# x copied in DRAM to the result's place, and the gated product added to it by GpSimd's stores

## What was changed

The sixteen blocks of x (1 MB each) are copied from DRAM to the output's place in DRAM, one every six quads from quad 57 on. In the last part VectorE writes the product of `gb` and `sl` as float32 into the room that held the partial sum, and no longer adds x. GpSimd issues the store of that room with `accum_op=add` to the output, two quads behind. Loads and stores of x in SyncE's program are gone, and all four parts use three rooms; in the last part a room is reloaded once its adding store has landed.

```diff
 def room(n):
-    m = n - Q_D
-    return m % 3 if part(n) < 3 else m % 2
+    return (n - Q_D) % 3
...
-            xl0 = sbd("xl0", [128, 2048], F32)
...
-        xl = [xl0[:], prev2[:]]
...
+        OUTS = {n: sum(room(a) == room(n) for a in DQ if part(a) == 3 and a <= n) for n in DQ}
...
             if part(a) < 3:
                 e.wait_ge(s_pst[room(a)].h, 16 * STORES[a])
             else:
-                e.wait_ge(s_g.h, 4 * (a - Q_D - 48) + 4)
+                e.wait_ge(s_po[room(a)].h, 16 * OUTS[a])
...
-            def load_x_block(n):
...
-                e.dma_start(xl[m % 2], xb_d[block(n)]).then_inc(s_xl[m % 2].h, 16)
+            def copy_x(i):
+                e.dma_start(out_d[i], xb_d[i]).then_inc(s_xc.h, 16)
...
-            def store_out(n):
-                m = fin(n)
-                e.wait_ge(s_fo.h, 4 * m + 4)
-                e.dma_start(out_d[block(n)], xl[m % 2]).then_inc(s_po[m % 2].h, 16)
...
-                if n - 2 >= Q_D + 48:
-                    store_out(n - 2)
...
-                if kind(n) == "d" and part(n) == 3:
-                    load_x_block(n)
...
+                if X_QUAD <= n < X_QUAD + 96 and (n - X_QUAD) % 6 == 0:
+                    copy_x((n - X_QUAD) // 6)
...
         @blk.gpsimd
...
+            def add_out(n):
+
+                if n < Q_D or part(n) < 3:
+                    return
+                m = fin(n)
+                if m == 0:
+                    e.wait_ge(s_xc.h, 16 * 16)
+                e.wait_ge(s_gm.h, 4 * m + 4)
+                e.dma_start(out_d[block(n)], prev[room(n)], accum_op=ALU.add).then_inc(s_po[room(n)].h, 16)
...
             for n in range(NQ):
                 nxt = 2 * (n // 4 + 1)
                 i = n - S2_QUAD + 2
+                add_out(n - 2)
...
+            add_out(NQ - 2)
+            add_out(NQ - 1)
...
                 s_t = sl[r][:, o:o + 512]
-                x_t = xl[r][:, o:o + 512]
+                p_t = prev[room(n)][:, o:o + 512]
                 e.wait_ge(s_sl[r].h, 16 * (fin(n) // 2 + 1))
                 e.wait_ge(s_g.h, m + 1)
-                s_gm.inc(e.tensor_tensor(s_t, gb[:], s_t, op=ALU.mult))
-                e.wait_ge(s_xl[r].h, 16 * (fin(n) // 2 + 1))
-                e.wait_ge(s_gm.h, m + 1)
-                s_fo.inc(e.tensor_tensor(x_t, s_t, x_t, op=ALU.add))
+                s_gm.inc(e.tensor_tensor(p_t, gb[:], s_t, op=ALU.mult))
```

More of the change, by code:

```diff
@@ L44 @@
 S2_QUAD = 52
+X_QUAD = 57
 def job(n):
@@ L250, in build_program @@
         s_pl = [sem(f"pl{i}") for i in range(3)]; s_pst = [sem(f"pst{i}") for i in range(3)]
-        s_po = [sem("po0"), sem("po1")]
-        s_xl = [sem("xl_0"), sem("xl_1")]; s_sl = [sem("sl_0"), sem("sl_1")]
-        s_g = sem("g"); s_gm = sem("gm"); s_fo = sem("fo")
+        s_po = [sem(f"po{i}") for i in range(3)]; s_xc = sem("xc")
+        s_sl = [sem("sl_0"), sem("sl_1")]
+        s_g = sem("g"); s_gm = sem("gm")
         DQ = range(Q_D, NQ)
@@ L546, in _ @@
                     load_raw(nxt + 1, 1)
-            store_out(NQ - 1)
-            for i in range(2):
-                e.wait_ge(s_po[i].h, 16 * 8)
         @blk.gpsimd
@@ L637, in _ @@
                     wsum(nxt - 1, 1, 1)
+            add_out(NQ - 2)
+            add_out(NQ - 1)
+            for i in range(3):
+                e.wait_ge(s_po[i].h, 16 * sum(room(a) == i for a in DQ if part(a) == 3))
         @blk.tensor
```

## The program it belongs to

```python
xn = layernorm(x)                                   # x: (8, 2048, 2048) float32
q, k, v = xn @ Wq.T + bq, xn @ Wk.T + bk, xn @ Wv.T + bv
phi_q, phi_k = elu(q) + 1, elu(k) + 1
context = phi_q * cumsum(phi_k * v, axis=1) * 128 ** -0.5
s = context @ Wo.T + bo
h = fwht(xn * SU_ug) / 64                           # normalized Walsh-Hadamard transform
up   = h @ W_up.T   * (Wscale_ug[:8192] * 64)
gate = h @ W_gate.T * (Wscale_ug[8192:] * 64)
y = fwht(silu(gate) * up * SU_dp) / 64              # 8192 wide
g = silu(y @ W_down.T * (Wscale_dp * 64))
out = x + s * g                                     # float32
```

## Where the time went without the edit

| | before |
|---|---|
| time, median of 3 runs | 3521.66 us (3512.72 to 4040.74) |
| time of the profiled execution | 3514.26 us |
| its span, slowest core | 3512.5 us (cores 3490.7 to 3512.5) |
| TensorE busy | 3312.3 us (94%) |
| VectorE busy | 1529.3 us (44%) |
| ScalarE busy | 1415.8 us (40%) |
| GpSimd busy | 1730.9 us (49%) |
| moved by DMA | 616.01 MB, mean 175 GB/s |
| DMA share, 2700 to 2900 us | 0.52 |
| DMA share, 3300 to 3400 us | 0.90 |
| VectorE busy, 3300 to 3400 us | 88.32 us of 100 |
| TensorE busy, 3300 to 3400 us | 83.99 us of 100 |

### Profiler output for the unedited kernel

The page is one execution under the profiler, slowest core; times in us unless marked ns, Lnnn a source line. Parts: engine busy times, 40 slices in busy tenths (PEclk is TensorE's granted clock), DMA queues, the critical chain, the costliest instruction groups (busy, mean ns, idle before and its releaser), DMA issues.

```text
span 3512.5 us, 51565 instructions; the slowest of 8 cores (3490.7 to 3512.5 us)
## 1 busy us (share of the span) xinstructions
PE 3312.3 (94%) x15298; PEld 1493.9 (43%) x15298; DVE 1529.3 (44%) x1983; ACT 1415.8 (40%) x2367; POOL 1730.9 (49%) x1273
## 2 busy tenths in 40 slices
PE   2799999989999999999999999999999999899898
PEld 2344444434444444444444444444444444344333
DVE  6676666573222222222222222223315163553887
ACT  5455555533444444444444444444433331111133
POOL 4655555455455454454454455455455344434432
PEclk9999999999999999999999999999999999999999
DMA  7347776564455554555555555557535376776987
GB/s 234 113 147 196 180 193 187 152 210 110 136 144 132 145 141 126 146 140 140 148 139 137 146 142 136 143 144 194 178 134 192 124 263 217 253 250 227 299 301 274
DMA packets 197227, 616.01 MB, mean 175 GB/s; under 512 B 20064, under 2 KB 106336, under 8 KB 143200
## 3 DMA queue, kind: packets, MB, share of 16 engines
q1 hardware_dynamic: 156224, 557.91, 49.1%
q0 software_dynamic: 18432, 33.56, 7.0%
q10 hardware_dynamic: 22304, 21.26, 3.1%
HBM read 465.85 MB, written 180.36 MB: 184 GB/s over the span
## 4 chain that ended last, share of the span: by engine, by line
PE 75%; DMA 10%; DVE 5%; issue 5%; ACT 3%; POOL 2%; DVEq 0%; ACTq 0%; SPq 0%; POOLq 0%
PE ps L726 72%; DMA raw<-wj 4%; POOL wring L561 1%; ACT wring L865 1%; PE ps_s L668 1%; PE ps_s L664 1%; DVE bset L988 1%; DVE sl L1063 1%; DMA ctx<-ctxst 1%; DMA bset<-y 1%; DVE stats L1085 1%; DMA out<-prev 1%; DMA xl<-xb 1%; ACT yst L844 1%; DMA acc<-f 1%
## 5 line engine op out<-in xcount | busy, mean ns | idle before, releaser
L726 PE MATMUL ps<-bset,wring 128*128 128x512 bf16 x14336 | 3223.8, 380 | 102.1 <-DVE bset L988 27.5
L726 PEld LDWEIGHTS ps<-bset,wring 128*128 128x128 bf16 x14336 | 1400.0, 98 | 1824.6 <-issue 169.0
L561 POOL TENSOR_TENSOR wring<-raw 128x512 bf16<-128x512 f32 x960 | 1249.2, 1326 | 743.5 <-PE ps L726 551.1
L1167 DVE TENSOR_TENSOR ps<-stg,ps 128x512 f32<-128x512 f32 x256 | 177.5, 693 | 993.7 <-ACT stg L951 983.7
L571 POOL TENSOR_TENSOR wring<-raw 128x1024 bf16<-128x1024 bf16 x160 | 368.2, 2330 | 464.5 <-PE ps L726 464.5
L1147 DVE TENSOR_TENSOR ps<-ps,stg 128x512 f32<-128x512 f32 x256 | 178.7, 698 | 526.6 <-PE ps L726 522.6
L951 ACT COPY stg<-ps 128x512 f32<-128x512 f32 x256 | 150.0, 586 | 609.0 <-PE ps L726 608.8
L865 ACT CAST wring<-raw 128x512 bf16<-128x512 f32 x384 | 218.3, 620 | 216.8 <-DMA raw<-wj 176.5
L585 POOL DMA_DIRECT2D wbf<-wd x128 | 72.8, 569 | 462.0 <-PE ps_s L668 454.4
L919 ACT COPY stg<-ps 128x512 f32<-128x512 f32 x256 | 149.6, 584 | 307.8 <-PE ps L726 307.8
L856 ACT CAST s2o<-ps_s 128x512 bf16<-128x512 f32 x256 | 150.5, 588 | 264.1 <-PE ps_s L668 263.4
(11 more groups left out here) (65 smaller groups left out, 1134.7 us busy)
## 6 DMA issues: line engine op xcount, KB each, us to landing
raw<-wj SPq DMA_DIRECT2D x192, 1024.0 KB, 6.6
f<-acc SPq DMA_DIRECT2D x37, 1024.0 KB, 7.9
wbf<-wd POOLq DMA_DIRECT2D x128, 256.0 KB, 4.5
y<-yst SPq DMA_DIRECT2D x256, 128.0 KB, 5.4
wr<-s2o SPq DMA_DIRECT2D x128, 256.0 KB, 3.4
bset<-y SPq DMA_DIRECT2D x32, 1024.0 KB, 11.7
raw<-wr SPq DMA_DIRECT2D x32, 1024.0 KB, 9.2
acc<-f SPq DMA_DIRECT2D x32, 1024.0 KB, 9.5
```

The source lines that it names most:

```text
L561: s_ws.inc(e.tensor_tensor(wring[j % 2][:, w * 1024 + u * 512:w * 1024 + (u + 1) * 512], raw[u][:, a * 512:(a + 1) * 512], raw[u][:, b * 5 ...
L726: ins = e.matmul(bank(q, role), wring[job(q) % 2][:, w * 1024 + k * 128:w * 1024 + (k + 1) * 128], b5d[:, b, half_of(q), k, :], start=(p i ...
L1167: s_c11.inc(e.tensor_tensor(bank(n, 2), vs[n % 2], bank(n, 0), op=ALU.subtract))
```

## A guess before measuring

The prediction took TensorE, busy 213.1 us and waiting 30.5 us, to bound the last sixteen quads. Terms -18 + 6 + 4 + 1 = -7 us took 3521.66 to about 3514 us; it predicted 3513 us, range 3494 to 3532.

## Measured

New time over old: 1.0082, so slower.

The changed kernel took 3549.05 us (median of 5 runs, 3539.22 to 4005.54) against 3519.55 us of the kernel before (median of 5, 3504.47 to 4040.74). The ratio is 1.0082, with a 95% interval of 1.0056 to 1.0108: 0.8% slower, or 29 us. The medians count some runs in which one die is disturbed; the ratio leaves these out. The profiled execution took 3541.06 us.

A forecast was written before the change was run, and what follows sets the result against it.

The forecast's parts named there:

- in a stretch with half its DMA share free: 1 us: Where the sixteen copies of x run: their added 16 MB read and written would cost only 1 us.
- 18 us were to come back: Last sixteen quads: TensorE regains 18 of 30.5 us of waits, VectorE no longer being late; waits at the stage's start stay.
- 6 for late rooms: Last sixteen quads: one adding store in four starts late behind GpSimd's weight sums; about three stalls of 2 us, 6 us.
- forecast -0.7 and +5 us: Kernel's end: the last add of x goes, 0.7 us less; the adding store lands some 5 us later than the plain one.
- The strongest way to a slower time: Last sixteen quads: adding stores over 20 us each, reloads late by 4 us per quad, 64 less 18 us: 3568 us.

## Review

### Why the prediction was wrong

The forecast was 3513 us, from four terms that add up to 7 us less than before; the kernel took 3549.05 us, 0.8% or 29 us more than before. The time is outside the range.

**The main cause: the sixteen copies of x, 27 us.** The prediction gave them 1 us, since half the DMA share was free where they run. The 96 quads in which they run took 1287.1 us instead of 1260.3 (median of the cores), and on the core that ended last 1300.0 instead of 1266.9. With the copies alone left out they took 1257.5 us, and the ratio to before went from 1.0082 to 0.9997 (0.9951 to 1.0044). The failed step is "in a stretch with half its DMA share free: 1 us". The share was so (0.54 busy before, 0.57 after), but a mean share says nothing of the one load that cannot wait: a raw weight load is issued only when GpSimd has freed its buffer, and what is made of it is soon needed. One such load landed after 11.7 us and TensorE stood still for 3.95 us, so it had some 7.8 us (an estimate from these two). Every second copy stood ahead of such a load in SyncE's queue, by 2.4 to 3.0 us; these loads then landed after 9.9 us in the median instead of 6.8, and the quad that uses them took 2.9 us more. TensorE's granted clock also fell from 1.00 to 0.50 around such standstills, for 12 us in all over the 96 quads against none before (medians of the cores). With the copy issued behind the load the 96 quads took 1268.0 us, so the order made 19 us of it and about 10 remained. That split is rough: one more execution with the copies ahead of the loads took 1297.3 us for these quads, and the four runs without copies 1257.5 to 1262.6.

**The last part: 18 us were to come back, less 6 for late rooms; 2.2 came.** The step behind the 18 us, that VectorE would no longer be late, held for its additions to the partial sums (TensorE's wait for those in `f` fell from 13.8 to 3.5 us) and failed in three quads. That there was time to be had was right, and more than forecast: with SyncE's plain stores, without the copies and the addition of x, the last part took 193.6 us instead of 219.8. How much of this is the additions and how much the loads of x, which are gone with them and for which VectorE had waited 8.5 us, was not tried apart. The term of 6 us was wrong in kind and size. The prediction looked for stalls at the reload of a room, from a store that GpSimd issues late behind its weight sums. It was GpSimd that waited, 119.1 us in all, for VectorE's products, and its sums stood right behind the stores. Such a store landed after 12 us, as estimated, but VectorE waited for a reload only 2.6 us in all. What cost 24 us, between 217.6 and 193.6, was mainly three quads of 19.8 us, 21 us more together than in the run whose GpSimd made the same waits but issued nothing (193.8 us). In each GpSimd issued a store and ran five weight sums right behind it, and one multiply of VectorE, otherwise 0.69 us, lasted 9.34 to 10.49 us; ScalarE's weight copies came late behind it, TensorE waited 17.2 us for them in the three quads, and each time its granted clock was 0.50 for a while (20.5 us in the last part, 3.4 us in the run without the issue, medians of the cores). With a plain store from GpSimd in place of the adding one it was the same (216.7 us, multiplies to 10.18 us), and there VectorE never waited for a reload. So the step missed is that an issue by GpSimd ahead of its sums can hold up VectorE for the whole run of them.

The Trainium skill, page "SBUF — State Buffer", section "SBUF: two separate sides", says that VectorE, with two SBUF inputs, and GpSimd contend for a shared port pair, held by one of them for its whole instruction. The rows of the kernel before agree: the additions with two SBUF operands took up to 2.43 us beside sums of 2.34 us, and those that read PSUM 0.68 us. In the changed kernel the hold lasts longer than one instruction: 10.49 us over five of them.

**The end: forecast -0.7 and +5 us, so about +4; measured +3.9** (from the start of VectorE's correction in quad 255 to the end, 17.3 to 21.2 us). The sum held, by luck: its two parts were both too small. With SyncE's plain stores and no addition of x the end took 13.9 us, 3.4 us less and not 0.7; the adding store from GpSimd put 7.3 us on top and not 5, 3.4 of them by GpSimd's plain store (17.3 us) and 3.9 by the addition.

**The strongest way to a slower time** was named as reloads coming late in every quad of the last part. The time did end on that side, but for another reason, in another stage.

With the terms as measured: copies +26.8, last part -2.2, end +3.9, together +28.5 us, against 29 us of the ratio. That they meet so closely is in part luck: the quads ahead of 57 took 3.1 us less and those from 153 to 191 1.9 us less than before, which is within what the cores of one execution differ by, and the median span grew by 25.3 us.

### What to carry to other kernels

Do not price an extra transfer by the free share of the DMA engines: look for the load behind it in the same queue that is issued just in time, and see how much slack it has. Before a transfer is moved to GpSimd's queue, see what GpSimd computes right behind the issue and which instructions of VectorE have two SBUF operands there; in this kernel a plain store from SyncE, without the addition, kept the last part 24 us shorter; whether SyncE could issue the adding one was not tried. Count more than the wait for a standstill of TensorE: around the two measured here (waits of 3.95 and 6.58 us) its granted clock was at half for 6.8 us each. A gain in one stage is not seen in a total until the stages are measured apart: here marks of one instruction per quad separated +26.8, -2.2 and +3.9 us.

### What the runs showed of the hardware

- One instruction of VectorE was held 10.49 us by five GpSimd instructions, 6.21 us by three, when a DMA issue of GpSimd stood directly ahead of them. Without that issue, five such instructions in a row let VectorE in after each (1.6 to 2.7 us), and took 2.34 to 2.36 us each instead of 2.14. In the changed kernel three sums that had waited for TensorE since the issue (1.91 us) let VectorE in too: its multiplies beside them took 1.61 and 1.63 us. It need not be a store: a load issued by GpSimd directly ahead of five sums held an operand combination for 6.50 us. It does not follow every such issue either: on another core of the changed kernel a combination had begun 0.22 us ahead of the first of five sums behind a load (2475.70 us), that sum took 2.13 us, and the later combinations at most 2.26. Why the issue has this effect no run shows.
- A store of 1 MB from GpSimd with addition cost GpSimd 0.855 us to issue and landed after 12 us; without the addition 0.531 us and 7.4 us; from SyncE it landed after 4.9 us, or after 7.5 us in the kernel before, where loads of x run beside it (medians of the last part).
- TensorE's granted clock was 0.50 from 984.0 to 990.9 us, where it stood for 3.95 us, and from 3366.6 to 3373.4 us, at the end of a standstill of 6.58 us and behind it; in both places it was 1.00 ahead and afterwards. Over quads 240 to 255 it was 0.50 for 20.5 us in the changed kernel and for 3.4 us in the run where GpSimd waits but issues nothing.
